# Self attention's loads split and its later loads held back to the loop's tenth step; the last stage's statistics, scaling and stores spread over four parts

## The chip, the core and the metric

The kernel runs on one core of a Trainium2 chip. The metric is the time of one execution on the device in microseconds (us), median of several runs; lower is better. Engines: PE (TensorE, matmuls; its weight loads are listed apart as PEld), DVE (VectorE), ACT (ScalarE), POOL (GpSimd) and SP (SyncE, which here only issues transfers). Each engine has its own queue of instructions and runs it in order; between engines there are semaphores. Transfers are carried out by 16 DMA engines.

## The reference

A decoder of two layers, with a layer norm behind each residual; B = 64 sequences of S = 128 tokens, D = 128, 16 heads of 8, all float32. Cut to what the change meets:

```python
x = layernorm(x + L0_attn(x))          # self attention by squared distances
x = layernorm(x + L0_xattn(ctx, x))    # cross attention, 77 context rows
x = layernorm(x + L0_moe(x))           # experts
x = layernorm(x + L1_attn(x))          # linear attention
x = layernorm(x + L1_xattn(x, ctx))    # cross attention
x = layernorm(x + L1_ffn(x))           # 15 tokens of each sequence go through a block, the rest pass

def layernorm(x): return (x - mean(x)) / sqrt(var(x) + 1e-5)

def L1_ffn(x):                         # per sequence
    w = x @ router_w + router_b        # pick the 15 best tokens
    x1 = x_sel + attention(rmsnorm(x_sel))
    x2 = x1 + gelu(rmsnorm(x1) @ w1) @ w2
    return scatter(x2 * w_sel) + x * (1 - sel_mask)
```

## The kernel before

The residual stream X (128 tokens on the partitions, 64 sequences, 128 columns; 4 MB) stays in SBUF through all stages. A stage is a block: each engine gets its own program, and a barrier of all engines stands between two blocks, together with the clearing of the block's semaphores. Order is by hand: the order of the code on each engine, and semaphores.

**The load ahead.** `load` brings the identity and the weights of the self attention, half of the transfers issued by SP, half by ACT, and waits for all.

**Self attention, `phase_a`.** It works on 64 pairs of sequences. `Steps` runs its loop: steps -2 to 5 are written out, then comes a real loop of two steps to a turn, then the last steps are written out again. In step n PE computes the scores of pair n (64 matmuls in the trace), turns back pair n-3, projects pair n+2 from xT, forms the values of n+1, attends n-1 and gives the output of n-3. ACT has the features and exponentials (semaphore `p_sb`, one per step), DVE operands, normalisation, residual and statistics, POOL copies xT's columns and adds the output's bias to xa. xT is x with D on the partitions, xa is x with tokens on the partitions; both are 4 MB, 512 KB of each in the first of three pieces (`first_in`, 8 pairs), the rest in two pieces under one semaphore (`landed`). SP issues these six transfers, then the 21 `later` ones (weights of the next stages, the context), then per eight steps the sums to DRAM and from there into X.

**Last stage, `phase_f`.** The 64 sequences are four parts of 16, taken as two pairs of parts, (0, 1) and (2, 3). Within a pair every step is done for the one part and then the other: GM (copies that spread the selection) on DVE, gather on PE, selected rows' norm (hn) on DVE, transposes on PE, hT on DVE, q, k, v on PE, attention, output projection, x1 and its square (ACT), second norm, two matmuls with Gelu between, VM, and the scatter as matmuls, which DVE adds to X in four instructions a part; 16 statistics (`bn_stats`, one per sequence) follow. POOL meanwhile has zeroed the selected tokens in X. Behind this block stand two more: `norm_rows`, which makes mean and 1/std of all 64 sequences, and `store_normed`, in which DVE and ACT scale four sequences each of every group of eight, and SP stores each group when both are done.

Of the kernel before, what the change touches and what calls it, by code (L numbers as in the profile page):

```python
# [168 lines left out]
def phase_a(nc, st, dram, later):  # L169
# [3 lines left out]
    N = S // 2  # L173
    plan = Steps(N, 2, 4, 6)
    FIRST = 8
    with ExitStack() as ctx:
        f = Frame(nc, ctx, "a")
        xT = f.sb("xT", [D, N, 128])
# [20 lines left out]
        (cst, wv_ps, wv_sb, first_in, landed, q_ps, f_sb, k_sb, v_ps, v_sb, s_ps,  # L199
         p_sb, av_ps, rec_sb, o_sb, oT_ps, oT_sb, out_ps, xb_sb, r_sb, st_sb, stored,  # L200
         back_in, later_in, vec, var_sb, std_sb, m_sb, m_ps, mean_sb) = f.sems(
            "cst", "wv_ps", "wv_sb", "first_in", "landed", "q_ps", "f_sb", "k_sb", "v_ps", "v_sb", "s_ps",
# [9 lines left out]
        def _(sp):  # L212
# [24 lines left out]
        def _(pool):  # L237
            nc.gpsimd.memset(mbd[:], 0.0).then_inc(cst, 1)
            nc.gpsimd.tensor_tensor(half[:], st.ident[:, 0:T], st.ident[:, T:2 * T], ALU.add).then_inc(cst, 1)
            pool.wait_ge(first_in, 32)  # L240

# [4 lines left out]
            def step(n, s):  # L246
                if isinstance(n, int) and n == plan.first - 1:
                    pool.wait_ge(landed, 64)
                if plan.has(n + 2):
                    columns(n + 2, s)  # L250
                if plan.has(n):
                    nc.gpsimd.tensor_tensor(xa[:, n, :], xa[:, n, :], st.w["a_outb"][:], ALU.add).then_inc(xb_sb, 1)
# [36 lines left out]
        def _(pe):  # L289
# [6 lines left out]
            pe.wait_ge(first_in, 32)  # L296
# [50 lines left out]
            def step(n, s):  # L347
                if plan.has(n):
                    scores(n, s)
                if plan.has(n - 3):  # L350
                    turn_back(n - 3, 1 - s)
                if isinstance(n, int) and n == plan.first - 1:
                    pe.wait_ge(landed, 64)
# [1420 lines left out]
def phase_f(nc, st, dram):  # L1774
# [11 lines left out]
    with ExitStack() as ctx:  # L1786
# [61 lines left out]

        ps = f.ps("ps", [128, 2, 4, 512])
# [24 lines left out]
        def _(sp):  # L1874
# [6 lines left out]
            sp.dma_start(packed[:].rearrange("p b k -> p (b k)"), flat).then_inc(pk_in, 16)  # L1881

# [15 lines left out]
        def _(dve):  # L1898
# [69 lines left out]

            for pair in pairs:
                for p in pair:  # L1970
# [4 lines left out]
                    last.then_inc(gm_sb, 1)  # L1975
                for p in pair:
# [18 lines left out]
                for p in pair:  # L1995
                    scale_rows(p, p % 2, xsel[:, p % 2], std_sb, rs_sb, hn_sb)
                for p in pair:
# [16 lines left out]
                for p in pair:  # L2014
                    s = p % 2
                    for half, ready_sem, sem in ((0, va_ps, va_sb), (1, vb_ps, vb_sb)):
# [7 lines left out]
                        if half == 0:  # L2024
                            done(dve, qT_sb, p)
                            spread_keys(vec, s, 0, 8).then_inc(km_sb, 1)
                for p in pair:
# [40 lines left out]
                for p in pair:  # L2068
# [3 lines left out]
                    b = NB * PG * p  # L2072
# [4 lines left out]
                    dve.wait_ge(r_sb, p + 1)  # L2077
                    for i in range(NB * PG):
# [409 lines left out]
```

## Time and profile before

| what | value |
|---|---|
| median of 3 runs | 2204.71 us (2202.43 to 2216.45) |
| profiled execution: its own time, its span | 2210.97 us, 2209.2 us |
| busy share of the span: PE, DVE, ACT, POOL | 90%, 66%, 52%, 35% |
| bytes moved by transfers | 157.29 MB, mean 71 GB/s |

The span runs from the first to the last instruction of the profiled execution. Times in the views are microseconds from its start. Matmuls appear as more than one record each, and a few records can be missing. "Granted clock" is the share of TensorE's full speed that the chip let it have: 1.00 is 2.4 GHz, 0.50 is 1.2 GHz. "DMA share" is the mean busy share of the 16 DMA engines. Idle time is given in brackets behind an instruction, with what ended it; "issue" there means that the engine waited for nothing that the profile shows.

### The profile page before, as it was taken

What the parts mean: (1) busy time and instruction counts of PE and PEld (TensorE: products, weight loads), DVE (VectorE), ACT (ScalarE), POOL (GpSimd) and SP (SyncE); (2) the same over time, 40 slices, a digit from 0 to 9 for tenths busy, and PEclk for the clock granted to TensorE, in tenths of its full rate; (3) what the DMA queues carried; (4) which work ended last, traced back from release to release, by engine and by line L of the source; (5) the groups of instructions that cost most, each with busy time, mean ns of one, the idle gap of its engine ahead of it and who ended that gap; (6) DMA issues with size and microseconds to landing.
All of it is one profiled execution on the core that took longest, in us unless ns stands there. A gap on an engine that the chain in (4) does not pass through costs nothing. (4 is left out here: it accounts for less than half of the span.)

```text
span 2209.2 us, 52958 instructions
## 1 busy us (share of the span) xinstructions
PE 1993.0 (90%) x18311; PEld 1415.6 (64%) x18311; DVE 1449.3 (66%) x3022; ACT 1138.7 (52%) x2060; POOL 771.8 (35%) x737
## 2 busy tenths in 40 slices
PE   6999959999989999999997999989999999994673
PEld 6999837676654444444444774448888888883452
DVE  3777769999964555455445973446777777774665
ACT  3666648888863333333334643335556655653223
POOL 1111146666632333333333430014444444441020
PEclk7999969999988999999999989999999999995766
DMA  7212220000004211111110006753222222221002
GB/s 276 39 20 37 48 66 8 9 7 7 6 1 149 89 74 42 77 77 61 54 77 1 0 2 264 306 198 95 81 81 83 80 83 82 83 60 49 1 1 76
DMA packets 124775, 157.29 MB, mean 71 GB/s; under 512 B 6605, under 2 KB 112077, under 8 KB 114637
## 3 DMA queue, kind: packets, MB, share of 16 engines
q1 hardware_dynamic: 124124, 155.73, 21.7%
q8 instruction: 43, 0.70, 0.1%
q10 hardware_dynamic: 576, 0.59, 0.1%
q14 instruction: 32, 0.25, 0.0%
HBM read 107.26 MB, written 49.05 MB: 71 GB/s over the span
## 5 line engine op out<-in xcount | busy, mean ns | idle before, releaser
L1476 POOL TENSOR_TENSOR e_pn<-e_p,e_rc 128x1232 f32<-128x1232 f32 x64 | 219.4, 3428 | 177.5 <-DVE e_rc L1709 177.5
L840 POOL TENSOR_TENSOR c_gu<-c_tb,c_sg 128x512 f32<-128x512 f32 x128 | 161.9, 1265 | 331.0 <-PE c_ps_y L885 166.5
L974 ACT ACTIVATE c_sg<-c_ps_a 128x512 f32<-128x512 f32 x160 | 95.6, 597 | 239.0 <-PE c_ps_b L870 238.9
L1561 PE MATMUL e_ps<-e_vo,EW 128*128 128x128 f32 x1280 | 175.3, 277 | 2.9 <-ACT EW L1629 2.9
L661 ACT ACTIVATE b_pT<-b_ps_t 77x512 f32<-77x512 f32 x256 | 145.0, 591 | 60.8 <-PE b_ps_t L593 56.0
L1530 PE MATMUL e_ps<-cT,e_g 128*128 (+1 forms) x1024 | 166.8, 296 | 5.2 <-ACT EW L1616 5.2
L869 PE MATMUL c_ps_a<-c_h,w_c_w 128*128 128x512 f32 x320 | 166.7, 603 | 0.0
L870 PE MATMUL c_ps_b<-c_h,w_c_w 128*128 128x512 f32 x320 | 164.3, 595 | 0.0
L885 PE MATMUL c_ps_y<-c_gu,w_c_w 128*128 128x512 f32 x320 | 163.3, 592 | 0.5 <-POOL c_gu L840 0.5
L1629 ACT ACTIVATE EW<-e_ps 128x512 f32<-128x512 f32 (+1 forms) x192 | 99.9, 523 | 123.6 <-PE e_ps L1550 123.6
L1561 PEld LDWEIGHTS e_ps<-e_vo,EW 128*128 128x128 f32 x1280 | 160.3, 193 | 3.8 <-issue 3.8
L1517 PE MATMUL e_ps<-EW,e_xT 128*128 128x308 f32 x512 | 147.9, 429 | 12.4 <-ACT EW L1616 12.4
L1048 DVE TENSOR_TENSOR c_tb<-c_ps_b,c_cb 128x512 f32<-128x512 f32 x128 | 88.1, 688 | 95.1 <-PE c_ps_b L870 95.0
L593 PE MATMUL b_ps_t<-identity,b_p 128*77 128x128 f32 x1024 | 149.1, 279 | 0.8 <-ACT b_pT L661 0.7
L533 POOL TENSOR_TENSOR b_p<-b_p,b_rc 128x1232 f32<-128x1232 f32 x64 | 143.9, 2249 | 10.0 <-DVE b_rc L704 9.3
L1530 PEld LDWEIGHTS e_ps<-cT,e_g 128*128 128x128 f32 x1024 | 141.9, 191 | 8.1 <-ACT EW L1616 7.9
L1616 ACT ACTIVATE EW<-e_ps 128x462 f32<-128x462 f32 (+1 forms) x192 | 98.2, 511 | 86.6 <-PE e_ps L1530 86.6
L1706 DVE TENSOR_REDUCE e_rs<-e_p 128x16 f32<-128x1232 f32 x64 | 91.9, 1436 | 77.2 <-ACT e_p L1622 77.2
L593 PEld LDWEIGHTS b_ps_t<-identity,b_p 128*77 128x77 f32 x1024 | 119.2, 150 | 29.0 <-issue 26.4
L1507 PE MATMUL e_ps<-e_wvo,cT 128*128 128x512 f32 (+1 forms) x312 | 135.9, 598 | 0.9 <-DVE e_g L1673 0.9
L1517 PEld LDWEIGHTS e_ps<-EW,e_xT 128*128 128x128 f32 x512 | 91.3, 188 | 47.0 <-ACT EW L1616 12.9
L870 PEld LDWEIGHTS c_ps_b<-c_h,w_c_w 128*128 128x128 f32 x320 | 61.1, 191 | 77.1 <-issue 77.1
(382 smaller groups left out, 4379.8 us busy)
## 6 DMA issues: line engine op xcount, KB each, us to landing
e_vo<-vo_dram SPq DMA_DIRECT2D x64, 640.0 KB, 4.5
vo_dram<-e_vb SPq DMA_DIRECT2D x38, 1024.0 KB, 3.9
c_cb<-cb_dram SPq DMA_DIRECT2D x32, 1024.0 KB, 5.6
out_dram<-X SPq DMA_DIRECT2D x8, 512.0 KB, 4.5
sums_dram<-a_xa SPq DMA_DIRECT2D x14, 256.0 KB, 3.6
X<-sums_dram SPq DMA_DIRECT2D x7, 512.0 KB
CTX<-ctx_dram SPq DMA_DIRECT2D x1, 2464.0 KB
b_ct<-ctxT_dram SPq DMA_DIRECT2D x32, 77.0 KB, 1.9
```

What stands on the lines that cost most here:

```text
L533: nc.gpsimd.tensor_tensor(p[:, s], p[:, s], rc[:, s % 2].unsqueeze(2).to_broadcast([S, H, SC]), ALU.mult).then_inc(pn_sb, 1)
L593: last = nc.tensor.transpose(ps_t[:, j % 2, S * g:S * g + S], p[:, s, 4 * g + j, :], st.ident[:])
L661: nc.scalar.activation(pT[0:SC, s % 2, j].rearrange("p g q -> p (g q)"), ps_t[:, j % 2, :], ACT.Copy).then_inc(t_sb, 1)
L840: nc.gpsimd.tensor_tensor(gu[:, i % GR, :], tb[:, i % 2, :], sg[:, q, :], ALU.mult).then_inc(gp_sb, 1)
L869: nc.tensor.matmul(ps_a[:, bank, :], w1, rhs, start=True, stop=True)
L870: nc.tensor.matmul(ps_b[:, bank, :], w2, rhs, start=True, stop=True).then_inc(sem, 1)
L885: nc.tensor.matmul(ps_y[:, s, :], st.w["c_w2"][:, SEQ[i], :], gu[:, i % GR, :], start=i == 0, stop=i == U - 1).then_inc(y_ps, 1)
L1476: nc.gpsimd.tensor_tensor(pn[:, s % 2, 0:SC, :], p[:, s % 2].rearrange("p h k -> p k h"), rc[:, s % 2].unsqueeze(1).to_broadcast([S, SC, H ...
L1507: nc.tensor.matmul(ps[0:rows(m), 4 * (m % 2) + j, :], st.cT[:, VC * m:VC * m + rows(m)], wvo[:, 512 * j:512 * j + 512], start=True, stop=T ...
L1517: last = nc.tensor.matmul(ps_s[:, i, 0:4 * SC], xT[:, s, :], kk[:, s // 2, 4 * i:4 * i + 4, s % 2, :], start=True, stop=True)
L1530: last = nc.tensor.matmul(ps_k[:, (h - a) * 2 * SC:(h - a + 1) * 2 * SC], g[:, 8 * (s % 2) + h, :], pair, start=True, stop=True)
L1561: last = nc.tensor.matmul(ps_y[:, 0:D], pT[:, s % 2, j, :], vo[:, s, j, :], start=j == 0, stop=j == PC - 1)
```

## The change

It has two parts.

In the self attention, xT becomes a tile of the caller (`st.XT`); its first two pairs come with the load ahead. The other transfers are: xT of pairs 2 to 7, xa of pairs 0 to 7, all the rest of xT, all the rest of xa, each under a semaphore of its own (`first_in`, `xa_first`, `landed`, `xa_in`). PE no longer waits at the start, but in step 0 ahead of the projection of pair 2, and in step 5 for the rest of xT alone; POOL waits in steps 0 and 5. SP issues the 21 later transfers when ten steps' exponentials are done.

In the last stage, the statistics of parts 0 and 1 move from the end of the first pair into the second pair's code, the statistics' constants and scaling are made per part of 16 sequences inside the stage (`spread`, `constants`, `shift`, `root`, `normal`), parts 0 and 1 are scaled by ACT alone and stored while the second pair runs, parts 2 and 3 are scaled half by DVE and half by ACT. `norm_rows` and `store_normed` behind the stage are gone, and their two barriers with them.

```diff
@@ phase_a, sync
-            for part, sem in ((slice(0, FIRST), first_in), (slice(FIRST, N // 2), landed), (slice(N // 2, N), landed)):
-                sp.dma_start(xT[:, part, :], dram["xT"][:, part, :]).then_inc(sem, 16)
-                sp.dma_start(xa[:, part, :], dram["x"][:, part, :]).then_inc(sem, 16)
+            sp.dma_start(xT[:, 2:FIRST, :], dram["xT"][:, 2:FIRST, :]).then_inc(first_in, 16)
+            sp.dma_start(xa[:, 0:FIRST, :], dram["x"][:, 0:FIRST, :]).then_inc(xa_first, 16)
+            sp.dma_start(xT[:, FIRST:N, :], dram["xT"][:, FIRST:N, :]).then_inc(landed, 16)
+            sp.dma_start(xa[:, FIRST:N, :], dram["x"][:, FIRST:N, :]).then_inc(xa_in, 16)
+            sp.wait_ge(p_sb, FIRST + 2)
             for dst, src in later:
                 sp.dma_start(dst, src).then_inc(later_in, 16)
@@ phase_a, tensor
-            pe.wait_ge(first_in, 32)
...
+                if isinstance(n, int) and n == 0:
+                    pe.wait_ge(first_in, 16)
                 if isinstance(n, int) and n == plan.first - 1:
-                    pe.wait_ge(landed, 64)
+                    pe.wait_ge(landed, 16)
@@ phase_f, sync
+            dst = out.rearrange("b s d -> s b d")
+            for p in range(PARTS):
+                a, m = OB * p, OB * p + (OB // 2 if p >= 2 else 0)
+                if m > a:
+                    sp.wait_ge(by_dve, OB // 2 * (p - 1))
+                    sp.dma_start(dst[:, a:m, :], st.X[:, a:m, :]).then_inc(gone, 16)
+                sp.wait_ge(by_act, sum(OB // 2 if q >= 2 else OB for q in range(p + 1)))
+                sp.dma_start(dst[:, m:a + OB, :], st.X[:, m:a + OB, :]).then_inc(gone, 16)
+            sp.wait_ge(gone, 16 * (PARTS + 2))
@@ phase_f, vector
+            def spread(p):
+                dve.wait_ge(r_sb, p + 1)
+                for b in range(OB * p, OB * p + OB):
+                    vec.bn_stats(st.STATS[:, b, :], st.X[:, b, :]).then_inc(st_sb, 1)
+            def constants(p):
+                dve.wait_ge(st_sb, OB * (p + 1))
+                done(dve, zs_sb, p - 2)
+                t, own = p % 2, slice(OB * p, OB * p + OB)
+                row_variance(dve, vec, zc_sb, lambda k: 8 * p + k, zv_sb, st.STATS[:, own, :], st.MEAN[:, own],
+                             zd[:, t], zv[:, t], zw[:, t])
...
+                if pair[0] == 2:
+                    spread(0)
+                    constants(0)
...
                     last.then_inc(r_sb, 1)
-                    dve.wait_ge(r_sb, p + 1)
-                    for i in range(NB * PG):
-                        vec.bn_stats(st.STATS[:, b + i, :], st.X[:, b + i, :]).then_inc(st_sb, 1)
-            dve.wait_ge(st_sb, B)
+                    if p >= 2:
+                        spread(p)
+                        constants(p)
+            for p in (2, 3):
+                shift(p)
+                for b in range(OB * p, OB * p + OB // 2):
+                    vec.tensor_scalar(st.X[:, b, :], st.X[:, b, :], st.MEAN[:, b:b + 1], st.RSTD[:, b:b + 1],
+                                      ALU.subtract, ALU.mult).then_inc(by_dve, 1)
@@ phase_f, scalar
+            def root(p):
+                done(act, zv_sb, p, 4)
+                done(act, zr_sb, p - 2, 2)
+                nc.scalar.activation(zs[:, p % 2], zv[:, p % 2], ACT.Sqrt).then_inc(zs_sb, 1)
+            def normal(p, a, b):
+                act.wait_ge(zr_sb, 2 * p + 2)
+                for b in range(OB * p + a, OB * p + b):
+                    nc.scalar.activation(st.X[:, b, :], st.X[:, b, :], ACT.Identity, scale=st.RSTD[:, b:b + 1],
+                                         bias=st.SHIFT[:, b:b + 1]).then_inc(by_act, 1)
...
+            normal(1, 8, 16)
+            root(2)
+            root(3)
+            normal(2, 8, 16)
+            normal(3, 8, 16)
@@ build
-                load(nc, first)
-                phase_a(nc, st, dram, second + later)
+                with ExitStack() as only_a:
+                    st.XT = only_a.enter_context(nc.sbuf_tensor("XT", [D, S // 2, 128], F32))
+                    load(nc, [(st.XT[:, 0:2, :], dram["xT"][:, 0:2, :])] + first)
+                    phase_a(nc, st, dram, second + later)
...
-        phase_f(nc, st, dram)
-        norm_rows(nc, st, "norm_out")
-        store_normed(nc, st, out)
+        phase_f(nc, st, dram, out)
```

What stands in a row on three engines, first before and then now. SP, from the end of the load ahead into the self attention; `L95` and `L211` are jumps between blocks, sizes are partitions x columns. Before:

```order
L104 DMA w_a_wqT<-a_wqT_dram 128x128
L104 DMA w_a_wv<-a_wv_dram 128x128
L95 UNCONDITIONAL_BRANCH
L211 UNCONDITIONAL_BRANCH
L225 DMA a_xT<-xT_dram 128x1024
L226 DMA a_xa<-x_dram 128x1024
L225 DMA a_xT<-xT_dram 128x3072
L226 DMA a_xa<-x_dram 128x3072
L225 DMA a_xT<-xT_dram 128x4096
L226 DMA a_xa<-x_dram 128x4096
L228 DMA w_b_wq<-b_wq_dram 128x128
```

The same place now, where the first of the later loads is L230:

```order
L104 DMA XT<-xT_dram 128x256
L104 DMA identity<-ident_dram 128x128
L104 DMA w_bd<-bd_dram 128x128
L104 DMA w_a_wq<-a_wq_dram 128x128
L104 DMA w_a_wqT<-a_wqT_dram 128x128
L95 UNCONDITIONAL_BRANCH
L211 UNCONDITIONAL_BRANCH
L224 DMA XT<-xT_dram 128x768
L225 DMA a_xa<-x_dram 128x1024
L226 DMA XT<-xT_dram 128x7168
L227 DMA a_xa<-x_dram 128x7168
L230 DMA w_b_wq<-b_wq_dram 128x128
```

The first piece of xT moved into the load ahead, whose last weight (a_wv) moved to ACT's half, and the other pieces became four.

DVE in the second pair of the last stage, from the normalised rows hn to hT. Before:

```order
L1967 TENSOR_TENSOR mod_hn<-mod_xsel,mod_rs 128x256
L1965 RECIPROCAL mod_rs<-mod_std 128x2
L1967 TENSOR_TENSOR mod_hn<-mod_xsel,mod_rs 128x256
L2000 TENSOR_SCALAR mod_hT<-mod_ps,mod_wf_ln 128x256 x2
L2007 TENSOR_TENSOR mod_qc<-mod_ps,mod_csr 128x512
```

And now:

```order
L1985 TENSOR_TENSOR mod_hn<-mod_xsel,mod_rs 128x256
L2002 RECIPROCAL RSTD<-mod_zs 128x16
L2004 SCALAR_TENSOR_TENSOR SHIFT<-MEAN,RSTD 128x16
L1990 BN_STATS STATS<-X 128x6 x16
L157 TENSOR_TENSOR MEAN<-STATS 128x16
L158 TENSOR_TENSOR mod_zd<-STATS 128x16
L159 TENSOR_TENSOR mod_zv<-STATS 128x16
L161 TENSOR_TENSOR mod_zw<-mod_zd 128x16
L162 TENSOR_SCALAR MEAN<-MEAN 128x16
L164 SCALAR_TENSOR_TENSOR mod_zd<-mod_zw,mod_zv 128x16
L166 TENSOR_SCALAR mod_zv<-mod_zd 128x16
L2045 TENSOR_SCALAR mod_hT<-mod_ps,mod_wf_ln 128x256 x2
```

Shift 0, the statistics of part 1 and its constants stand between hn and hT, 25 instructions in a place that had none.

ACT in the second pair, from the exponentials to the second norm. Before:

```order
L2125 ACTIVATE mod_sc<-mod_sm 128x512 x2
L2084 ACTIVATE mod_PT<-mod_ps 128x512 x2
L2084 ACTIVATE mod_oT<-mod_ps 128x256 x2
L2137 ACTIVATE mod_sq<-mod_x 128x256 x2
L2140 ACT_TABLE_LOAD
```

And now:

```order
L2192 ACTIVATE mod_sc<-mod_sm 128x512 x2
L2152 ACTIVATE X<-X,SHIFT,RSTD 128x128 x8
L2135 ACTIVATE mod_PT<-mod_ps 128x512 x2
L2135 ACTIVATE mod_oT<-mod_ps 128x256 x2
L2152 ACTIVATE X<-X,SHIFT,RSTD 128x128 x8
L2208 ACTIVATE mod_sq<-mod_x 128x256 x2
L2211 ACT_TABLE_LOAD
```

Two groups of eight scalings (of X) stand between instructions of the second pair here, one of them between oT and the square.

## Rows read from the trace of the kernel before

**Rows 1.** Windows: stretch, length, busy PE PEld DVE ACT POOL (instructions), PEclk, DMA, GB/s

```profile
12.28:24.98 12.70, 10.75 (x214) 9.54 (x215) 5.46 (x11) 7.68 (x10) 2.57 (x8) 1.00 1.01 430
24.98:26.84 1.86, 0.01 (x2) 0.00 (x0) 1.78 (x6) 0.00 (x0) 0.00 (x0) 0.90 0.99 414
26.84:33.07 6.23, 6.23 (x127) 5.66 (x126) 1.17 (x5) 2.47 (x3) 0.70 (x2) 0.50 0.86 283
...
42.50:49.50 7.00, 7.00 (x132) 6.21 (x133) 2.35 (x9) 2.64 (x4) 0.70 (x2) 0.50 0.78 258
...
60.00:268.00 208.00, 208.00 (x6339) 187.70 (x6343) 153.91 (x442) 143.52 (x220) 38.24 (x109) 1.00 0.21 35
```

**Rows 2.** Timeline of PE, steps 0 to 6: start, length, instruction [idle before]

```profile
12.28 2.05 PE L301 MATMUL a_ps_q<-a_xT,w_a_wq 128*128 128x128 f32 x8 [3.22 <-DMA a_xa<-x_dram]
...
24.62 0.37 PE L316 MATMUL a_ps_s<-a_qa,a_ka 32*64 32x64 f32 x16
26.84 1.07 PE L316 MATMUL a_ps_s<-a_qa,a_ka 32*64 32x64 f32 x48 [1.85 <-issue]
...
34.87 0.72 PE L316 MATMUL a_ps_s<-a_qa,a_ka 32*64 32x64 f32 x27 [1.80 <-issue]
...
52.77 0.91 PE L316 MATMUL a_ps_s<-a_qa,a_ka 32*64 32x64 f32 x64
```

**Rows 3.** Timeline of PE in the loop: scores of two steps, four steps apart

```profile
83.28 0.91 PE L316 MATMUL a_ps_s<-a_qa,a_ka 32*64 32x64 f32 x64
...
98.47 0.91 PE L316 MATMUL a_ps_s<-a_qa,a_ka 32*64 32x64 f32 x64
```

**Rows 4.** Timeline of all engines: first load, value constants, last later load

```profile
7.08 0.33 SPq L225 DMA_DIRECT2D a_xT<-xT_dram  x1
...
9.10 0.28 ACT L258 ACTIVATE a_val<-a_ps_out 128x128 f32<-128x128 f32 x1 [0.74 <-PE a_ps_out L293]
...
48.67 0.43 SPq L228 DMA_DIRECT2D w_d_bo<-d_bo_dram  x1
```

**Rows 5.** DMA queues: packets, MB, share

```profile
q8 instruction: 43, 0.70, 0.1%
```

**Rows 6.** Timeline of PE and DVE at the turn between the pairs

```profile
2084.96 7.13 PE L2280 MATMUL mod_ps<-mod_VM,mod_GT 128*128 128x512 f32 x16 [1.06 <-DVE mod_VM L2066]
...
2096.83 3.19 DVE L2079 BATCH_NORM_STATS2 STATS<-X 128x6 f32<-128x128 f32 x16
2099.93 0.61 DVE L1974 COPY mod_GM<-mod_G 128x128 f32<-128x128 f32 x4
...
2106.05 0.17 DVE L1979 TENSOR_TENSOR mod_wM<-mod_ps,mod_wf_own 128x16 f32<-128x16 f32 x1 [5.50 <-PE mod_ps L2183]
```

**Rows 7.** Timeline of DVE in the second pair: hn, then hT

```profile
2115.98 0.42 DVE L1967 TENSOR_TENSOR mod_hn<-mod_xsel,mod_rs 128x256 f32<-128x256 f32 x1
2116.65 1.02 DVE L2000 TENSOR_SCALAR mod_hT<-mod_ps,mod_wf_ln 128x256 f32<-128x256 f32 x2 [0.25 <-PE mod_ps L2189]
```

**Rows 8.** Timeline of DVE in the stage before: the same constants, first and last

```profile
1627.41 0.22 DVE L157 TENSOR_TENSOR MEAN<-STATS  x1
...
1628.28 0.17 DVE L166 TENSOR_SCALAR e_fv<-e_fd 128x4 f32<-128x4 f32 x1
```

**Rows 9.** Timeline of ACT in the second pair: the square of x1

```profile
2155.88 0.42 ACT L2137 ACTIVATE mod_sq<-mod_x 128x256 f32<-128x256 f32 x1 [1.22 <-DVE mod_x L2051]
```

**Rows 10.** Timeline of the tail, and a window of its end

```profile
2174.27 2.48 DVE L2075 TENSOR_TENSOR X<-mod_ps,X 128x512 f32<-128x512 f32 x4 [1.13 <-PE mod_ps L2280]
...
2190.39 12.42 ACT L2306 ACTIVATE X<-X,SHIFT,RSTD 128x128 f32<-128x128 f32 x32 [1.54 <-PEq L50]
2190.41 8.29 DVE L2299 TENSOR_SCALAR X<-X,MEAN,RSTD 128x128 f32<-128x128 f32 x32 [0.72 <-PEq L50]
...
2200.00:2205.00 5.00, 0.00 (x0) 0.00 (x0) 0.00 (x0) 2.81 (x8) 0.00 (x0) 0.50 1.00 282
```

**Rows 11.** Sum of windows 2122.1 to 2132.8, 2136 to 2142, 2163.2 to 2178

```profile
sum 31.50, PE 24.16 PEld 16.14 DVE 23.35 ACT 9.29 POOL 5.50; mean PE 8.05 PEld 5.38 DVE 7.78 ACT 3.10 POOL 1.83
```

More of the change, by code:

```diff
@@ L177, in phase_a @@
         f = Frame(nc, ctx, "a")
-        xT = f.sb("xT", [D, N, 128])
+        xT = st.XT
         xv = f.sb("xv", [D, 2, 128])
@@ L1771, with phase_f @@
 PI_SAFE = 3.1415925
-def phase_f(nc, st, dram):
+def phase_f(nc, st, dram, out):
     GROUPS, PG, NB = 8, 2, 8
@@ L1967, in scale_rows, with shift @@
                 vec.tensor_tensor(hn[:, s], src, rs[:, s].unsqueeze(2).to_broadcast([R, PG, D]), ALU.mult).then_inc(sem, 1)
+            def spread(p):
[8 more added lines that the diff above has]
+                             zd[:, t], zv[:, t], zw[:, t])
+            def shift(p):
+                own = slice(OB * p, OB * p + OB)
+                dve.wait_ge(zs_sb, p + 1)
+                vec.reciprocal(st.RSTD[:, own], zs[:, p % 2]).then_inc(zr_sb, 1)
+                dve.wait_ge(zr_sb, 2 * p + 1)
+                vec.scalar_tensor_tensor(out=st.SHIFT[:, own], in0=st.MEAN[:, own], scalar=-1.0, in1=st.RSTD[:, own],
+                                         op0=ALU.mult, op1=ALU.mult).then_inc(zr_sb, 1)
             for pair in pairs:
@@ L1996, in _ @@
                     scale_rows(p, p % 2, xsel[:, p % 2], std_sb, rs_sb, hn_sb)
+                if pair[0] == 2:
+                    shift(0)
+                    spread(1)
+                    constants(1)
                 for p in pair:
@@ L2026, in _ @@
                             spread_keys(vec, s, 0, 8).then_inc(km_sb, 1)
+                if pair[0] == 2:
+                    shift(1)
                 for p in pair:
@@ L2099, in _ @@
                     copy(GT[:, s].rearrange("p g t -> p (g t)"), ps[:, s, 2, 0:PG * S]).then_inc(xs_sb, 1)
+                if pair[0] == 2:
+                    root(0)
                 for p in pair:
@@ L2121, in _ @@
                     last.then_inc(ka_sb, 1)
+                if pair[0] == 2:
+                    root(1)
+                    normal(0, 0, 8)
                 for p in pair:
@@ L2133, in _ @@
                     copy(oT[:, s].rearrange("p g r -> p (g r)"), ps[:, s, 3, 0:PG * R]).then_inc(oT_sb, 1)
+                if pair[0] == 2:
+                    normal(1, 0, 8)
                 for p in pair:
@@ L2281, in _ @@
                     last.then_inc(sc_ps, 1)
-def store_normed(nc, st, out):
-    with ExitStack() as ctx:
-        f = Frame(nc, ctx, "store")
-        PARTS = 8
-        step = B // PARTS
-        (low, high, gone) = f.sems("low", "high", "gone")
-        block = f.block()
-        dst = out.rearrange("b s d -> s b d")
-        @block.vector
-        def _(dve):
-            for i in range(PARTS):
-                for b in range(step * i, step * i + step // 2):
-                    nc.vector.tensor_scalar(st.X[:, b, :], st.X[:, b, :], st.MEAN[:, b:b + 1], st.RSTD[:, b:b + 1],
-                                            ALU.subtract, ALU.mult).then_inc(low, 1)
-        @block.scalar
-        def _(act):
-            for i in range(PARTS):
-                for b in range(step * i + step // 2, step * i + step):
-                    nc.scalar.activation(st.X[:, b, :], st.X[:, b, :], ACT.Identity, scale=st.RSTD[:, b:b + 1],
-                                         bias=st.SHIFT[:, b:b + 1]).then_inc(high, 1)
-        @block.sync
-        def _(sp):
-            for i in range(PARTS):
-                sp.wait_ge(low, step // 2 * (i + 1))
-                sp.wait_ge(high, step // 2 * (i + 1))
-                sp.dma_start(dst[:, step * i:step * i + step, :], st.X[:, step * i:step * i + step, :]).then_inc(gone, 16)
-            sp.wait_ge(gone, 16 * PARTS)
 def rows(a):
```

19 lines of the change are left out of this document (14 added, 5 removed).

## The prediction, on record before the change was run

> **What bounds the kernel now.** The span is 2209.2 us, and the change touches only its first 60 us and its last 120 us; the stages between keep their instructions, so I read just these two stretches.
>
> For the beginning I read first the windows of the self attention [rows 1]: in the loop, from 60 to 268 us, TensorE is busy the whole time at a granted clock of 1.00; ahead of it there is a gap of 1.86 us in which PE does nothing, and then stretches at 0.50, that is 1.2 GHz instead of 2.4. The DMA share is 0.78 to 1.01 up to 49.5 us and 0.21 in the loop. Then the timeline of PE in the same stretch [rows 2]: the score matmuls of one step stop in the middle of one unbroken run of 64, where the code has no wait: after 16 of them (gap 1.85 us) and in the next step after 37 (1.80). The reader counts what lies between the stops: 127 matmuls [rows 1]. A stop at equal numbers of instructions, inside a run without a wait, is the engine waiting for its own code; the transfers that keep the DMA engines full stand beside it. A third, shorter one follows. Undisturbed steps are 3.80 us apart [rows 3] ((98.47 - 83.28) / 4), while from the scores of step 2 at 24.62 to those of step 6 at 52.77 four steps take 28.15 us: **12.95 us lost**, 3.65 of it in these two stops and most of the rest at half clock. Ahead of this, PE's first projection waits 3.22 us for the tile of x [rows 2]; the rest of what it needs is there at 9.38 us [rows 4].
>
> For the end I read the timelines of DVE and ACT in the last stage, around the turn from the first pair of parts to the second [rows 6], the place ahead of the first transpose's consumer [rows 7] and the tail [rows 10]. The tail is a chain: add, 16 statistics, add, 16 statistics on DVE, a stage of constants, a stage of scaling, and stores at a DMA share of 1.00.
>
> **The change, first part: the loads.** (a) The first two pairs of xT move into the load ahead. ACT's queue there gets five transfers instead of four, one issue of about 0.45 us more (an estimate from the spacing of SP's issues, 0.43 us for one [rows 4]). PE's first projection then waits for the constants at 9.38 instead of for x until 12.28: 2.9 - 0.5 = **2.4 us gained**; at worst nothing, if the larger load ahead ends late by all of it.
>
> (b) The later loads (weights of the next stages and the context, whose last one SP issues at 48.67 us [rows 4]) now wait for the tenth exponential. So the 8.4 MB of x, which move at 430 GB/s [rows 1], have the DMA engines alone and end at about 27 us (8.4 MB at 0.43 MB/us are 19.5 us, from the first issue at 7.08 us on [rows 4]), and then nothing moves until the loop runs. The first stop lies inside that time: PE comes to it 2.4 us earlier while the transfers end no sooner; I keep its 1.85 us. The second and third stops lie behind it, and I let them go. The clock stays low after the first stop; in the trace before, it came back at 49.5 after PE had run on from 42.50 without a stop, 7.0 us [rows 1]. I take the same 7.0 us here. Those hold 3.5 us of full-speed work, the rest of the four steps (4 x 3.80 - 0.37 = 14.83 us from the restart on) runs at full speed: 7.0 + 11.3 = 18.3 us from the restart to the scores of step 6, against 52.77 - 26.84 = 25.93 before. **7.6 us gained**. The bounds: 12.95 if the first stop goes too; 0 if the stops are no matter of the transfers. I take the middle value because the first stop's surroundings, a full DMA, stay as they are.
>
> (c) What waits behind the new wait on SP: 21 loads, some 5.7 MB, then all stores of the stage and the reloads behind each. The loads start near 60 us and, at the 258 to 283 GB/s of the windows behind 26.84 [rows 1], hold the first store (due after eight residuals) back by some 20 us. Each later group of eight steps takes 30 us, against two stores and a reload of 0.5 MB each, so SP has caught up after two or three of the nine groups, far ahead of the stage's end: 0. The later loads are used only in the next stage: 0. The split of the wait for x (xT for PE, xT and then x for GpSimd) comes five steps later than the data: 0.
>
> **Second part: the last stage.** Durations from [rows 6 to 10]; eight scalings on ACT cost 8 x 12.42 / 32 = 3.1 us, the seven instructions of the constants 1.04 us [rows 8], the two of a shift 0.3 us (two sevenths of that, an estimate).
>
> (d) The statistics of parts 0 and 1 leave the turn between the pairs. The second add then starts when PE's last of 16 matmuls is through, 2084.96 + 7.13 and 0.3 to release it, about 2092.4 us, and ends at 2094.8; the copies that release PE's gather come there instead of at 2099.93: **5.1 us gained**.
>
> (e) The statistics and constants of part 0 stand after those copies: 3.19 + 1.04 = 4.2 us, beside a wait of 5.50 us for PE [rows 6]: 0. If PE were faster there, that cover would go, but what it hides would come sooner too.
>
> (f) Shift 0, the statistics and the constants of part 1 stand between the normalised rows and hT: 0.3 + 3.19 + 1.04 = 4.5 us on DVE, and hT waited only 0.25 us there [rows 7]. PE has nothing else to do. **4.3 us lost**: the gain of (d) is handed back.
>
> (g) Eight scalings stand on ACT between the last oT copy and the square: 3.1 us in an idle time of 1.22 [rows 9], **1.9 us lost**, since DVE, then PE wait for the square. The other groups of eight and shift 1 stand ahead of waits that are longer or about as long: 0, at worst 1 us together.
>
> (h) The tail, from the add of part 2 to the end, took 2209.2 - 2174.27 = 34.9 us [rows 10]. Now: two adds, 32 statistics and two times the constants, 2 x (2.48 + 3.19 + 1.04) = 13.4 us; a shift 0.3; 16 scalings on ACT, 6.2 us (DVE does 16 beside them in 8.29 / 2 = 4.1): 19.9. Behind the last scaling came 6.4 us before (2209.2 - 2202.8), with the DMA engines full from 2200 to 2205, since more stores had been issued than had moved; one store of eight takes a median of 4.5 to land. Half the output is stored by then, so I take the middle, 5.4: 25.3 us, **9.6 us gained**.
>
> Sum of the second part: -5.1 + 4.3 + 1.9 - 9.6 = -8.5. Sum of the first: -2.4 - 7.6 = -10.0. Together **-18.5 us**. The profiled execution took 2210.97 us (1.8 around its span), so it would take 2192.5; the median of the runs shown lies 6.3 lower, and on it the forecast is 2204.7 - 18.5 = **2186.2 us**.
>
> **The rivals.** *All stops go.* If the code also comes in time during the transfer of x (fewer, larger transfers are queued), (b) is 12.95: -2.4 - 12.95 - 8.5 = -23.9, 2180.8 us. For it: block boundaries come at other moments; against it: the DMA share stays at 1.0 until 27 us.
>
> *The stops are PE's own*, straight code outrunning its supply whatever the DMA does: then (b) is 0 and -2.4 - 8.5 = -10.9 gives 2193.8. Against it: the third stop, with the transfers nearly through, is the shorter one, and the last straight steps ahead of the loop show none.
>
> *The stops move into the loop.* The later loads now run beside the loop's turns. If the turns fetched their code anew, the loss of 12.95 us would come back there: -10.0 + 12.95 - 8.5 = -5.5, 2199.2 us. Against it: PE's queue moved only 43 packets for the whole program [rows 5], about 0.70 MB, and the loop showed no gap while stores ran. The Trainium skill, "Runtime: NRT & Kernel Launch", section "Instruction fetch mechanics", speaks for this rival: a taken branch whose target is outside the two pages held forces a fetch before execution goes on. By that rule every turn would pay; no idle time in 208 us of the loop [rows 1] bears it out here.
>
> *Slower: the second pair stays at half clock.* (f) and (g) lengthen PE's idle times, and the stretches of the second pair that ran at a granted 0.98 to 1.00 hold 24.2 us of PE work [rows 11]. At 1.2 GHz they would take up to 24.2 us more; from 18.5 us on, the whole gain is eaten. In full: -18.5 + 24.2 = +5.7, 2210.4 us. Against it: part of that work lies beside DVE's, and in the trace before these stretches ran at full clock though PE had waited ahead of them too.
>
> **How the numbers follow.** Forecast 0.47; all stops go 0.25; PE's own stops 0.13; stops in the loop 0.11; half clock 0.04. One per cent, about what a measurement of this kernel tells from no change, is 22 us: below 2182.7. That takes the first rival and a little of the forecast, 0.27; slower by over 1% needs more than the last rival's full price, 0.02. The range goes down to the first rival less 3 us that PE's gather could gain if its clock holds over the shorter idle time at the turn, 2178, and up to the loop's rival with 1 us for (g), 2200.
>
> **What would show it.** PE's first projection near 9.9 us; one stop in the scores near 22.5 us and none between 30 and 60; the granted clock at 1.00 from about 32 us; no PE gap while the later loads run; the copies of GM directly behind the second add, hT 4.5 us behind hn; the square about 2 us later behind oT; some 25 us from the add of part 2 to the end. A second low stretch in the prologue, a gap in the loop or a tail over 30 us would make the forecast wrong.

## The result, and the profile after

The changed kernel took **2192.84 us** (median of 6 runs, 2189.16 to 2196.43) beside 2207.84 for the kernel before in the same series (6 runs, 2202.43 to 2216.45): a ratio of **0.9929, 95% interval 0.9906 to 0.9952**, that is 15.7 us less (10.6 to 20.8). Forecast were 18.5 us less. The profiled execution took 2192.23 us, with a span of 2190.4; the spans of the two profiles differ by 18.8 us. One run of the experiment on the tail took 2923.57 us, at a mean granted clock of 0.65 where the others have 0.94 to 0.95, and is left out of its ratio as slow.

Windows of the changed kernel's self attention (columns as in [rows 1]); the last two are a quiet stretch and the loop while the later loads run:

```profile
9.77:22.78 13.01, 11.00 (x214) 9.80 (x214) 5.46 (x11) 7.72 (x10) 2.12 (x6) 1.00 1.03 439
22.78:24.44 1.66, 0.00 (x1) 0.00 (x1) 1.58 (x6) 0.00 (x0) 0.00 (x0) 1.00 1.14 484
24.44:29.59 5.15, 5.15 (x126) 4.64 (x127) 1.08 (x4) 2.47 (x3) 0.70 (x2) 0.67 0.66 282
29.59:30.39 0.80, 0.00 (x1) 0.00 (x0) 0.76 (x4) 0.00 (x0) 0.00 (x0) 1.00 0.00 0
30.39:37.00 6.61, 6.61 (x144) 5.87 (x144) 3.21 (x9) 2.64 (x4) 0.70 (x2) 0.57 0.01 2
40.00:58.00 18.00, 18.00 (x551) 16.15 (x549) 13.82 (x40) 11.54 (x19) 2.82 (x8) 1.00 0.02 4
58.00:80.00 22.00, 22.00 (x685) 19.92 (x683) 16.02 (x48) 14.70 (x25) 4.23 (x12) 1.00 0.76 230
```

The reader is to see two gaps of PE, not one: 1.66 us beside full DMA engines, and 0.80 us at a DMA share of 0.00, each followed by a stretch at a lower granted clock; it was at 1.00 again at about 38 us. From 40 us on nothing is lost, and the later loads cost the loop nothing (22.00 of 22.00 us busy). The same in PE's timeline, with the first projection and the scores of step 6, against [rows 2]:

```profile
9.77 2.07 PE L305 MATMUL a_ps_q<-XT,w_a_wq 128*128 128x128 f32 x8 [0.37 <-ACT a_val L263]
...
24.44 1.02 PE L320 MATMUL a_ps_s<-a_qa,a_ka 32*64 32x64 f32 x48 [1.66 <-issue]
...
30.39 0.48 PE L320 MATMUL a_ps_s<-a_qa,a_ka 32*64 32x64 f32 x28 [0.80 <-issue]
...
44.11 0.91 PE L320 MATMUL a_ps_s<-a_qa,a_ka 32*64 32x64 f32 x64
```

The first projection comes 2.51 us earlier and the scores of step 6 8.66 us earlier. The last stage, DVE's timeline from the turn to hT, against [rows 6, 7]:

```profile
2079.95 2.48 DVE L2122 TENSOR_TENSOR X<-mod_ps,X 128x512 f32<-128x512 f32 x4 [0.95 <-PE mod_ps L2356]
2082.36 0.62 DVE L2012 COPY mod_GM<-mod_G 128x128 f32<-128x128 f32 x4
2082.90 3.18 DVE L1990 BATCH_NORM_STATS2 STATS<-X 128x6 f32<-128x128 f32 x16
...
2088.48 0.17 DVE L2020 TENSOR_TENSOR mod_wM<-mod_ps,mod_wf_own 128x16 f32<-128x16 f32 x1 [1.31 <-PE mod_ps L2259]
...
2098.40 0.42 DVE L1985 TENSOR_TENSOR mod_hn<-mod_xsel,mod_rs 128x256 f32<-128x256 f32 x1
2098.75 0.24 DVE L2002 RECIPROCAL RSTD<-mod_zs 128x16 f32<-128x16 f32 x1
...
2103.29 0.87 DVE L2045 TENSOR_SCALAR mod_hT<-mod_ps,mod_wf_ln 128x256 f32<-128x256 f32 x2
```

The copies stand directly behind the second add; the statistics of part 0 lie beside PE's gather with 1.31 us of wait left; hT comes 4.5 us behind the end of hn. Then the square behind its eight scalings (ACT), its consumer (DVE) and the first matmuls of the feed-forward (PE), and the tail, against [rows 9, 10]:

```profile
2141.08 3.17 ACT L2152 ACTIVATE X<-X,SHIFT,RSTD 128x128 f32<-128x128 f32 x8
2144.16 0.40 ACT L2208 ACTIVATE mod_sq<-mod_x 128x256 f32<-128x256 f32 x1
...
2144.59 0.42 DVE L1977 TENSOR_REDUCE mod_ms<-mod_sq 128x2 f32<-128x256 f32 x1 [2.22 <-ACT mod_sq L2208]
...
2149.48 6.16 PE L2341 MATMUL mod_ps<-mod_hT,mod_wf_w 128*128 128x256 f32 x16
...
2164.01 2.48 DVE L2122 TENSOR_TENSOR X<-mod_ps,X 128x512 f32<-128x512 f32 x4 [1.13 <-PE mod_ps L2356]
...
2177.93 6.27 ACT L2152 ACTIVATE X<-X,SHIFT,RSTD 128x128 f32<-128x128 f32 x16 [0.15 <-DVE SHIFT L2004]
```

The tail takes 2190.4 - 2164.01 = 26.4 us instead of 34.9, of which 6.2 lie behind the last scaling (2184.2).

One piece of the 18.8 us belongs to no edit. At the start of the cross attention, whose code is the same, DVE's cast reads in the profile before and in the profile after:

```profile
287.29 3.88 DVE L691 CAST b_identb<-identity 128x128 bf16<-128x128 f32 x1
```

```profile
278.26 0.43 DVE L697 CAST b_identb<-identity 128x128 bf16<-128x128 f32 x1
```

From the end of the self attention to the first matmul of the later self attention the profile before takes 905.99 us, the profile after 902.79. All eleven experiments below show a cast of 0.43, one of them with the old loads, and take 902.5 to 904.3 us for this stretch, so about 3 us of the difference are chance of the one profile before. That 18.8 - 3.2 = 15.6 comes so near the timed 15.7 shows little: single profiles differ by more in other stretches (below).

### The profile page after: what moved, and what is told of

It reads as the page before. It is cut to its first block and busy times, and to the rows that moved or that the text cites. A ratio compares the mean times of both kernels' runs of the same rounds, so it can differ in the third digit from the quotient of the medians.

```text
span 2190.4 us, 52954 instructions
## 1 busy us (share of the span) xinstructions
PE 1987.7 (91%) x18311; PEld 1409.8 (64%) x18311; DVE 1445.2 (66%) x3032; ACT 1142.4 (52%) x2079; POOL 772.0 (35%) x737
## 5 line engine op out<-in xcount | busy, mean ns | idle before, releaser
L1523 PE MATMUL e_ps<-EW,e_xT 128*128 128x308 f32 x512 | 147.8, 429 | 12.4 <-ACT EW L1622 12.4
L599 PEld LDWEIGHTS b_ps_t<-identity,b_p 128*77 128x77 f32 x1024 | 118.5, 150 | 29.4 <-issue 26.4
```

The source lines that it names most:

```text
L599: last = nc.tensor.transpose(ps_t[:, j % 2, S * g:S * g + S], p[:, s, 4 * g + j, :], st.ident[:])
L1523: last = nc.tensor.matmul(ps_s[:, i, 0:4 * SC], xT[:, s, :], kk[:, s // 2, 4 * i:4 * i + 4, s % 2, :], start=True, stop=True)
```

## The experiments

Ratios are to the kernel before in the same series, whose median was 2212.2, 2210.3 and 2212.1 us in the three series of experiments. The changed kernel itself ran only in the series of the result (2207.8 beside it), so differences of medians against it are good to a few us. By the ratios the experiments lie 2 to 4 us further below it (or less far above it) than by the medians given here.

**The two parts apart.** The new loads with the old last stage:

```diff
-        phase_f(nc, st, dram, out)
+        phase_f(nc, st, dram)
+        norm_rows(nc, st, "norm_out")
+        store_normed(nc, st, out)
```

> The self attention's loads as in the changed kernel, the last stage and the final norm as before. Theory (the traced sum): the first part is worth 2.5 us at the start and 6 to 6.5 us in the straight steps, so 8.5 to 9.2 us, a ratio of 0.9960, and the rest of the 18.8 us by which the profiled spans differ ahead of the last stage (3.1 us at the start of the cross attention) is chance and not in the median. Rival: those 3.1 us come with the new loads; then 12 us, 0.9945. My prediction said 10.0 us, 0.9955. In the trace: two stops in the straight steps, scores of step 6 near 44 us.

Measured: 0.9948 (0.9934 to 0.9962), 11.5 us less. In its profile the two stops that were expected were one, of 3.03 us, and the scores of step 6 came at 43.20:

```profile
25.32 1.07 PE L320 MATMUL a_ps_s<-a_qa,a_ka 32*64 32x64 f32 x48 [3.03 <-issue]
```

And the old loads with the new last stage:

```diff
-                with ExitStack() as only_a:
...
+                load(nc, first)
+                phase_a(nc, st, dram, second + later)
```

> The loads as before, the last stage as in the changed kernel. Theory: pair turn -5.4, hT +4.2, square +1.7, lower clock in the matmuls of the feed-forward +1.5, tail -8.5: 6.5 us gained, a ratio of 0.9970. My prediction said 8.5 us (0.9961), without the 1.5 us of the clock and with a tail one us shorter. Rival: the two parts do not add up (the end alone gives 4 us or less, or over 9), if what the end gains depends on when the loop ends.

Measured: 0.9971 (0.9952 to 0.9989), 6.4 us less, next to the theory's 6.5; but the interval, 2.4 to 10.6 us, also holds the prediction's 8.5 and times that the rival allows (4 us or less, over 9). The two add up to 17.9, inside the interval of the whole. Of the loads, the interval holds theory and rival alike; but the cast took 0.43 us in both, so the rival's reason falls, and another shows. The second kernel has the old loads, and its profile has other stops than the profile before at the same places. The third stop before, then the three of this kernel:

```profile
42.50 0.52 PE L316 MATMUL a_ps_s<-a_qa,a_ka 32*64 32x64 f32 x16 [0.62 <-issue]
```

```profile
27.06 0.77 PE L316 MATMUL a_ps_s<-a_qa,a_ka 32*64 32x64 f32 x48 [1.32 <-issue]
...
38.11 0.72 PE L316 MATMUL a_ps_s<-a_qa,a_ka 32*64 32x64 f32 x27 [7.32 <-issue]
...
48.22 0.52 PE L316 MATMUL a_ps_s<-a_qa,a_ka 32*64 32x64 f32 x16 [4.13 <-issue]
```

Same code, same places, 1.85, 1.80, 0.62 us in one execution and 1.32, 7.32, 4.13 in another. What the stops cost is not one number. It also shows in the times: 28 runs of the kernel before, taken beside these, lie between 2202.8 and 2217.6, the 12 with the new loads alone between 2197.0 and 2204.5.

**What the stops wait for.** Two kernels: the later loads directly behind x, as before; and no transfer of x beside PE's straight steps at all.

```diff
-            sp.wait_ge(p_sb, FIRST + 2)
             for dst, src in later:
```

> The changed kernel without SP's wait for the tenth exponential: the later loads follow directly behind x. Theory (the stops are long because the transfers hold up the engine's own code): the third stop and a long second one return, the scores of step 6 come near 50 us instead of 44.1, and the time is 6 us above the changed kernel, a ratio to before of 0.996. Rival (the stops are PE's own, and the gain came from the earlier start alone): as the changed kernel within 1 us, 0.993.

Measured: 0.9960 (0.9943 to 0.9978); four stops of 0.76, 2.65, 2.71 and 1.46 us, and the scores of step 6 at 52.72. The theory: the rival's 0.993 lies outside the interval, and the scores of step 6 come even later than forecast (52.7 instead of 50).

```diff
             pe.wait_ge(cst, 4)
+            pe.wait_ge(landed, 16)
+            pe.wait_ge(xa_in, 16)
             def project(n):
```

> The changed kernel with PE's first projection held until all of x has landed, so that no transfer runs beside the straight steps. PE then starts near 27.5 us instead of 9.8. Theory (transfers make the stops): no stop in the straight steps, or two below 0.3 us, and steps 3.8 to 4.4 us apart from the first on (the clock low only at the start); time 12 us above the changed kernel. Rival (PE's own): stops of 0.8 us or more after the same counts of matmuls as in the changed kernel, the scores of steps 0 and 6 28 us apart as there, and the time 17.7 us above it.

Measured: 2208.86 us in one run. PE starts at 29.28 us, and the windows of its straight steps hold no gap that waits for issue; scores come at 35.30, 38.52, 42.25, 45.45, 49.19, 52.93 and 56.67:

```profile
33.00:37.00 4.00, 4.00 (x76) 3.64 (x77) 2.41 (x5) 1.67 (x3) 0.71 (x2) 1.00 0.00 0
37.00:58.00 21.00, 20.53 (x633) 18.58 (x633) 14.59 (x40) 14.58 (x22) 4.46 (x12) 1.00 0.02 4
```

The theory's first form (no stop); "PE's own" falls by the trace. The time alone would not tell: it lies 16.0 us above the changed kernel by the medians, 12.4 by the ratios, beside 12 (theory) and 17.7 (rival). In the profile 19.5 us of later start, less 6.9 in the steps (below), make 12.6, and at the end of the self attention it is 13.0 us behind (284.59 against 271.60); the rest arises later, in code that is the same, nearly all of it in the first pair of the last stage.

That leaves the changed kernel's second stop, beside idle DMA engines. The instruction queue [rows 5] can be dated: in windows of 0.1 us, the table of DMA queues shows in which one a packet of 16 KB (0.70 MB / 43) lies. That this queue carries PE's code is read from how its packets go with PE's stops.

| execution | packet of code at | PE goes on at | behind it |
|---|---|---|---|
| before | 24.3, 31.9, 39.8 | 26.84, 34.87, 42.50 | 2.5, 2.9, 2.7 |
| after | 22.0, 28.0 | 24.44, 30.39 | 2.4, 2.4 |
| old loads, new end | 24.6, 35.3, 45.4 | 27.06, 38.11, 48.22 | 2.5, 2.8, 2.8 |
| x first | 38.9, 42.7, 46.4 | no stop | |

Every stop in the table ends 2.4 to 2.9 us behind a packet (the one with xa held, below, 2.2). In the changed kernel x fills the DMA engines until 28.0 us (windows of 1 us):

```profile
27.00:28.00 1.00, 1.00 (x9) 0.78 (x9) 0.00 (x0) 0.50 (x1) 0.04 (x1) 0.53 1.02 418
28.00:29.00 1.00, 1.00 (x40) 0.97 (x46) 0.00 (x0) 0.95 (x2) 0.66 (x2) 1.00 0.01 0
```

The block that PE needs at 29.59 moves at 28.0, the moment they are free, and can be used at 30.4. So the stop stands beside idle engines and was still made by the transfer of x. In the undisturbed kernel the packets come 3.3 us or more ahead of the places where the others stop (16 matmuls into the scores of step 2, 37 into those of step 3), and two of them 0.3 and 0.4 us behind such a place: PE enters one block of code, and the packet of the next one moves. In the changed kernel that took 3.5 us (24.44 to 28.0), with the old loads 8.3 (27.06 to 35.3), both beside full DMA engines.

**Transfers out of the way.** If so, holding back the second part of xa (3.7 MB) should clear the stops.

```diff
+            sp.wait_ge(p_sb, 4)
             sp.dma_start(xa[:, FIRST:N, :], dram["x"][:, FIRST:N, :]).then_inc(xa_in, 16)
```

> The changed kernel with the second part of xa (3.7 MB) held until the fourth exponential, near 27 us, so that the DMA engines are idle from about 18.5 to 27 us. Theory (the code waits behind the transfers of x): the first two stops go or fall below 0.3 us, the scores of step 6 come at 38 to 40 us instead of 44.1, and the time is 4 to 6 us below the changed kernel, 0.991. Rival 1: a stop only moves to the next block, beside the held transfer (30 to 36 us): 0 to 2 us. Rival 2: GpSimd, which waits for xa in step 5, comes too late and holds PE ahead of the loop: slower than the changed kernel by up to 3 us.

Measured: 0.9916 (0.9896 to 0.9936), median 2192.91: not told apart from the changed kernel. Rival 1 held. The first two stops are gone (packets at 20.0, 23.6 and 28.0), and a third has come beside the held transfer, issued at 28.26; its packet came at 34.3. The windows ahead of it, of the stop, and behind it:

```profile
29.20:34.48 5.28, 5.20 (x181) 4.41 (x177) 3.94 (x13) 2.90 (x5) 0.29 (x1) 1.00 1.07 405
34.48:36.55 2.07, 0.00 (x0) 0.00 (x0) 1.64 (x4) 0.00 (x0) 0.00 (x0) 1.00 0.98 416
36.55:45.00 8.45, 8.45 (x140) 7.59 (x141) 2.79 (x8) 4.42 (x7) 1.23 (x4) 0.61 0.21 86
```

The lower clock behind the stop costs more than the gap (8.45 us at 0.61 are some 3.3 us of full-speed work lost, an estimate), and it reaches past the scores of step 6: from those of step 0 to those of step 7 it takes 30.6 us, beside 30.7 to 33.4 in the four profiles with the loads as changed and two stops. The next kernel cuts the held transfer into pieces of 2.1 us.

```diff
-            sp.dma_start(xa[:, FIRST:N, :], dram["x"][:, FIRST:N, :]).then_inc(xa_in, 16)
+            for k in range(4):
+                part = slice(FIRST + 14 * k, FIRST + 14 * k + 14)
+                sp.wait_ge(p_sb, k + 2)
+                sp.dma_start(xa[:, part, :], dram["x"][:, part, :]).then_inc(xa_in, 16)
```

> The changed kernel with the second part of xa in four pieces of 0.9 MB, issued behind the second, third, fourth and fifth exponential (21.5 to 32 us). Theory (a block of PE's code is asked for as PE enters the block ahead of it, about 4 us before it is needed; its packet comes 1 to 2 us later on idle DMA engines and behind whatever is queued on busy ones, and PE runs some 2.4 us behind the packet): no piece (2.1 us) holds a packet back for long, the stops fall below 0.6 us each, and the scores of step 6 come at 38 to 40 us instead of 44.1; 4 to 6 us below the changed kernel, a ratio to before of 0.991 or less, allowing for what differs from execution to execution. Rival (any transfer at a block boundary costs a full stop and the clock with it): one stop of 2 us remains as with xa held in one piece, within 2 us of the changed kernel.

Measured: **0.9892** (0.9877 to 0.9907), median 2188.34, 4.5 us below the changed kernel's; its longest run (2188.51) is shorter than the shortest of the changed kernel (2189.16). The theory, but for a stop above its 0.6 us. Two short stops are left (packets at 24.1 and 32.6), and the clock stays at 1.00 through them:

```profile
26.45 0.48 PE L323 MATMUL a_ps_s<-a_qa,a_ka 32*64 32x64 f32 x28 [0.54 <-issue]
...
35.05 0.34 PE L323 MATMUL a_ps_s<-a_qa,a_ka 32*64 32x64 f32 x6 [0.69 <-issue]
...
38.21 0.91 PE L323 MATMUL a_ps_s<-a_qa,a_ka 32*64 32x64 f32 x64
```

```profile
22.00:36.00 14.00, 12.76 (x406) 11.34 (x393) 10.25 (x28) 7.83 (x14) 1.70 (x5) 1.00 0.73 254
```

Its five runs lie within 0.6 us of each other (2187.9 to 2188.5), where the kernel before scatters over 10 us beside them. From the scores of step 0 to those of step 6 the profiles give:

| loads | us |
|---|---|
| old (two executions) | 34.5, 40.3 |
| later loads at once | 36.9 |
| as changed (six executions) | 26.9, 27.0, 27.6, 28.3, 28.6, 29.3 |
| xa held in one piece | 25.0 |
| xa in pieces (two executions) | 22.7, 22.7 |
| x first | 21.4 |

**The steps of the second pair.** The statistics of part 1 were moved into DVE's wait of 9.31 us ahead of x1, both shifts behind the transposes, and the scalings of part 1 behind the last Gelu.

```diff
-                if pair[0] == 2:
-                    shift(0)
-                    spread(1)
-                    constants(1)
...
+                if pair[0] == 2:
+                    shift(0)
                 for p in pair:
                     s = p % 2
                     done(dve, qkv_ps, p)
...
+                if pair[0] == 2:
+                    spread(1)
+                    constants(1)
                 for p in pair:
                     s = p % 2
                     done(dve, y_ps, p)
...
-            normal(1, 8, 16)
+            normal(1, 0, 16)
```

> The changed kernel with the steps of parts 0 and 1 put into longer waits: shift 0 behind hT, the statistics and constants of part 1 behind the softmax (DVE waits 9.31 us there), shift 1 behind the second hT, the root of part 1 between the two oT copies, all 16 scalings of part 1 behind the last Gelu. Theory (terms f and g are delays on the path): hT comes 4.2 us earlier, the square 1.7 us, and with less idle time the feed-forward's matmuls are 1.5 us shorter: 6 to 7.5 us below the changed kernel, a ratio to before of 0.990. Rival: the shorter idle times bring nothing, since the end waits for something else (the stores of parts 0 and 1, now later): within 1 us of the changed kernel, 0.993.

Measured: **0.9879** (0.9857 to 0.9902), median 2184.15, 8.7 us below the changed kernel's, more than the theory's 6 to 7.5. hT waits for PE again, 0.25 us as in [rows 7], and what moved into the long wait lies free (5.13 of 9.31 us are left):

```profile
2103.14 1.02 DVE L2041 TENSOR_SCALAR mod_hT<-mod_ps,mod_wf_ln 128x256 f32<-128x256 f32 x2 [0.25 <-PE mod_ps L2265]
...
2140.17 0.42 DVE L2097 TENSOR_TENSOR mod_x<-mod_ps,mod_xsel 128x256 f32<-128x256 f32 x1 [5.13 <-PE mod_ps L2329]
```

Only the eight scalings ahead of the square moved:

```diff
-                if pair[0] == 2:
-                    normal(1, 0, 8)
...
-            normal(1, 8, 16)
+            normal(1, 0, 16)
```

> The changed kernel with the eight scalings of part 1 that stand ahead of the square moved behind the last Gelu, nothing else. Theory: the square follows its x1 directly, the sums of squares wait 0.48 us as before instead of 2.22, and the feed-forward's first matmuls take 4.7 us again instead of 6.16 because PE's idle time ahead of them is as long as before: 3.2 us from add(2) on. Rival (the clock there hangs on what comes earlier): 1.7 us, and the matmuls stay at 6.2 us.

Measured: 2189.89 us in one run. The wait for the square is 0.48 us again, where every kernel with the eight scalings ahead of it has 2.22 or 2.23; the feed-forward's first matmuls take 5.34 us, neither 4.7 nor 6.2. From add(0), the first add of part 0, to add(2) it takes 84.94 us instead of the changed kernel's 87.49, but that settles nothing between theory and rival, since the same code scatters as much:

| second pair | add(0) to add(2), us |
|---|---|
| old (two executions) | 85.5, 85.6 |
| as changed (seven executions) | 85.0, 85.0, 85.0, 85.1, 87.5, 87.5, 87.7 |
| without the eight scalings | 84.9 |
| steps in longer waits (three executions) | 78.0, 78.1, 78.2 |

The first pair, which no edit touches, scatters too: from the first matmul of the last stage to add(0) it takes 93.6 to 93.9 us in five of the thirteen profiles and 96.1 to 96.9 in eight.

**The tail.** Shift 2 ahead of the statistics of part 3, ten batches (sequences) of part 2 on ACT beside them, 13 batches on DVE and 9 on ACT at the end; the stores of parts 2 and 3 are cut to match.

```diff
+                    if p == 3:
+                        shift(2)
                     if p >= 2:
                         spread(p)
...
             root(2)
+            normal(2, 0, 10)
             root(3)
-            normal(2, 8, 16)
-            normal(3, 8, 16)
+            normal(3, 7, 16)
```

> The changed kernel with the tail interleaved: shift 2 stands ahead of the statistics of part 3, ACT scales ten batches of part 2 beside them, and 13 batches on DVE and 9 on ACT are left behind the last constants. Theory (the tail is a chain on DVE and ACT): the last scaling ends 2.2 us earlier, at about 2182.0, and the end follows it: 2 us below the changed kernel, a ratio to before of 0.992. Rival (the stores bound the tail): the last scaling ends earlier and the end does not, 0.993, with a longer time behind the last scaling than 6.2 us.

Measured: 0.9902 (0.9880 to 0.9925), median 2190.09, 2.8 us below the changed kernel's. From the add of part 2 to the end 24.5 us instead of 26.4; 6.4 lie behind the last scaling, so the chain bounds the tail, and the stores only follow.

**Together.** The end with the edits of the second pair and of the tail, then the pieces of xa as well; no other lines.

> The steps of parts 0 and 1 in the longer waits and the interleaved tail together, loads as in the changed kernel. Theory (the two lie one behind the other on one chain): the sum of both, 8 to 10 us (the profiles: 7.5 and 2.1), below the changed kernel, a ratio to before of 0.988. Rival (the stores of part 1, later now, and the tail's meet): the time behind the last scaling grows from 6.2 to over 8 us and 2 us of it are lost.

Measured: **0.9862** (0.9844 to 0.9880), median 2180.27, 12.6 below the changed kernel's, beside 8.7 and 2.8 for its parts and the theory's 8 to 10. Behind the last scaling lie 6.5 us, so the stores do not meet, as the rival had it.

> Both of the above. Theory: the parts add up, 12 to 15 us below the changed kernel, a ratio to before of 0.9865. Rival: the loads' pieces bring nothing, and it is the same as the end alone within 2 us.

Measured: **0.9851** (0.9831 to 0.9870), median 2179.28, the fastest here, 33 us below the kernel before. It is 13.6 us below the changed kernel, as the theory has it, and also within the rival's 2 us of the new end alone: over that the pieces bring 1 us in the medians, and the intervals overlap. Whether their 4.5 us add up there stays open. In the two profiles the lead is 4.4 us at the scores of step 6 and 0.5 us at the add of part 0 (2075.42 against 2075.88); 2.4 us of it go between the first matmul of the later self attention and that add, where the first pair took 96.6 us here and 93.6 there.

## Why the prediction was right, and where not

The time lies inside the range, 6.6 us above the forecast in the medians, 2.9 above it by the ratio (0.9929 x 2204.71 = 2189.1). Step by step:

(a) Start: 2.4 forecast, 2.51 measured. Right.

(b) The straight steps: **the picture was wrong, the size was near.** "One stop near 22.5 us" came, but a second low stretch, which the prediction names as a sign of being wrong, came too: a second stop at 29.59, and the granted clock at 1.00 again only at about 38 us instead of 32. I took a stop to need a busy DMA engine at its own moment; the code's packet had been held up earlier, and PE could use it only some 2.4 us behind. Four of the six profiles with these loads show two stops; the loads alone and the tail's kernel show one (3.03 and 1.93 us). From start to step 6 the profile gained 6.2 us (8.66 - 2.51) instead of 7.6. That this is so near is partly luck: as the old loads' stops differ from execution to execution (34.5 and 40.3 us from step 0 to step 6), 7.6 lies inside what the profiles give for it: 5.2 to 13.4, between the nearest and the farthest pairs of the table.

(c) SP's order: 0. Right; SP starts the later loads at 58.13 and PE loses nothing in the loop.

(d) 5.1 forecast; wM, DVE's first step behind PE's gather, comes 17.57 us earlier, where the first add had come 12.18 earlier: 5.4. Right.

(e) Free with 1.31 us of wait left. Right.

(f) 4.3 lost forecast; the lead at hT falls from 17.57 at wM to 13.36: 4.2. Right. That it was avoidable shows where the steps stood in a longer wait.

(g) 1.9 lost forecast, 1.74 measured on DVE. What I left out is the clock behind it: PE's matmuls of the feed-forward took 6.16 us at a granted 0.60 instead of 4.69 at 0.79, 1.5 us more. In the six other executions with the same second pair they took 5.57 to 6.33, in the other one with the old second pair 5.12, in the four without the eight scalings 5.23 to 5.72: how much of the 1.5 hangs on the delay stays open. From add(0) to add(2) the forecast, 1.1 us lost, lies between what the profiles give: 1.9 lost here, 0.5 gained in four other executions of the same code.

(h) Mis-sized: 9.6 forecast, 8.5 measured: 6.2 us behind the last scaling instead of 5.4, and 0.3 more ahead of it, most of it at the last shift (0.5 from its start to the scalings instead of 0.3). I halved a difference that was not there to halve: from the last scaling to the end it was 6.4 us before, 6.2 after, and 6.4 with the tail interleaved. From add(0) to the end the second part gained 6.6 us in the changed kernel's profile and 9.0 in the four others named in (g), around a forecast of 8.5.

The rivals. *All stops go* needed an idle DMA engine, as the undisturbed steps show; here it did not come. *The stops are PE's own* gave 2193.8, within 1 us of the measured median, and is refuted all the same: no stop without transfers. A time that fits does not carry a mechanism. *The stops move into the loop*: no idle time of PE from 58 to 80 us beside a DMA share of 0.76. The loop's two steps hold 230 matmuls (115 a step in PE's timeline), 1.8 times the 127 between two stops, so the loop is about two blocks of code long. The rule of the Trainium skill ("Runtime: NRT & Kernel Launch", section "Instruction fetch mechanics") is for a branch whose target lies outside the two pages held. The prediction's "by that rule every turn would pay" took the loop to be longer than that without a row for it, so the rule is not tested here. The same section of the Trainium skill says that the engine fetches the next page of code while it runs the current one, and that crossing a 16 KiB boundary costs one DMA tail-bump, mostly hidden. The undisturbed steps agree; the stops of 0.43 to 7.32 us beside the transfers or just behind them do not. *Half clock for the second pair* did not come; the feed-forward's 1.5 us in (g) are the nearest to it.

## What to carry to other kernels

The code of PE's unrolled steps came through the same DMA engines as its data: a large transfer beside it stopped PE at equal counts of instructions, the clock often fell behind the stop, and the run times scattered. Transfers in pieces of some 2 us with gaps between them let the code through, with stops of 0.43 to 0.69 us left. A difference of 2 to 3 us in a stage between two single profiles shows little here: code that no edit touched differed by as much. A step that is moved off one path should go into the longest wait behind it, not into the next gap: 4.2 of the 5.4 us gained at the turn were handed back 15 us later.

## What the runs showed of the hardware

PE ran on 2.2 to 2.9 us behind the packet that held its code, for stops of 0.43 to 7.32 us. Beside busy DMA engines the same stop took 1.80 us in one execution and 7.32 in another. The clock behind a stop does not follow from its length. Stops of 0.54 and 0.69 us had no granted clock below 1.00 behind them and one of 0.80 us had 0.57; and the same stop of 1.93 us was followed by 1.00 in the first kernel of "Together", by 0.50 in the one of "The tail":

```profile
24.64:28.40 3.76, 3.75 (x126) 3.39 (x127) 0.82 (x4) 2.38 (x3) 0.70 (x2) 1.00 0.89 378
```

```profile
24.66:27.00 2.34, 2.33 (x54) 2.22 (x55) 0.29 (x1) 1.02 (x1) 0.00 (x0) 0.50 0.94 404
```

One cast on DVE took 3.88 us in one of thirteen profiles and 0.43 in the others; in that one its end falls on the end of a memset of GpSimd (287.58, 3.51 us), which began 0.29 us behind it, as it did in the profile after (278.55, 3.59 us). What decided it was not tried.
